# Turning a recurrence's state on ScalarE and VectorE in place of TensorE products, with the carried products one channel later

## The chip, the core and the metric

One core of a Trainium2 chip runs the whole program. The metric is the device time in microseconds. TensorE makes the matrix products, ScalarE (in code `act`), VectorE (`dve`) and GpSimd (`pool`) do the elementwise work, SyncE (`sp`) issues nearly all transfers. The engines run side by side and meet at semaphores. TensorE's granted clock is shown as a share of 2.4 GHz.

## The reference

The input `x` is 128 x 64 x 1024 (batch, channels, time). First comes a small network over the channels with weights chosen per batch row; then a long convolution over time in each of the 64 channels, whose kernel is that of a diagonal state-space model with 64 complex modes:

```python
h = einsum('bct,bch->bht', x * cmask, W_sess[ids]) + b_sess[ids]
x = x + (einsum('bht,hs->bst', gelu(h), W2) + b2) * tmask
dtA = (-exp(log_A_real) + 1j * A_imag) * exp(log_dt)[:, None]
Ct = (C[..., 0] + 1j * C[..., 1]) * (exp(dtA) - 1) / A
K = 2 * einsum('hn,hnl->hl', Ct, exp(dtA[:, :, None] * arange(1024))).real
y = irfft(rfft(x, 2048) * rfft(K, 2048))[..., :1024] + x * D
x = x + y * mask
```

## The kernel before

**Stage one** takes the batch in 64 pairs through the network and stores the result, `x1`, channel by channel in a scratch tensor. Beside it GpSimd computes the tables of the convolution for all channels, and near its end the short tables of channels 0 and 1.

**Stage two** takes the 64 channels one after the other (`h`; eight slots `s`, loop index `i`). The change is here. A channel's 128 x 1024 block is cut into four chunks of 256. The output of a chunk is its *own* part, a product with a Toeplitz matrix of the first 256 values of the kernel (`own`, 6 products), and a *carried* part, the effect of all earlier chunks. For the carried part there is a state per chunk boundary, c = 0, 1, 2: 128 rows (64 modes, real and imaginary) by 128 batch rows. State 0 comes from chunk 0 alone (`take_in`, 6 products with the table `in_tab`). State c is chunk c's own intake plus state c - 1 turned by a rotation with decay over one chunk, which before is 3 products with `turn_tab` (L1189). `carried` multiplies the states with `out_tab` (9 products). All products are f16 in three terms (high x high, high x low, low x high), so each operand exists as a high and a low half. A high half is a ScalarE copy with a scale (`split_u` L777, `split_in` L783, `split_state` L788), a low half a VectorE subtraction (L959, L967, L980); the high half of `out_tab` is made by GpSimd (L491) and its low half by VectorE (`split_out`, L975).

For each channel GpSimd makes `gen` (L486 twice, L487), from which come `out_tab` and, transposed by TensorE (`turn_gen`, L1166), `in_tab`; it also makes `turn_tab`. TensorE transposes the next channel's block in two halves q (`turn`, L1159). ScalarE scales a finished output bank (`unscale`, L794), and VectorE adds it into the block under the mask (`finish`, L990). SyncE then stores the block, loads the block seven channels on into the slot before, and the Toeplitz matrix four channels on.

The order on every engine is written out by hand. In one step TensorE runs: take-in 0, transposes q0 of the next channel, own 0, take-in 1 with the turn of state 0, `turn_gen` and transposes q1 of the next channel, own 1, take-in 2 with the turn of state 1, own 2 and 3, carried 1 to 3. ScalarE runs split_state 0, unscale of the channel before (second half), split_u q0, split_state 1, split_in, unscale (first half), split_u q1, split_state 2. VectorE follows it with the low halves and the two `finish`. State 0 lies in PSUM bank 6, which the transposed table shares; states 1 and 2 in bank 7.

A `sem_inc` on a counter named `..._passed` stands between some waits and the instruction that they guard.

Of the kernel before, what the change touches and what calls it, by code (L numbers as in the profile page):

```python
# [13 lines left out]
P = 128  # L14
# [10 lines left out]
def build_cond_residual(  # L25
# [56 lines left out]
    with ExitStack() as ctx:  # L82
# [58 lines left out]
        turn_c = sb("turn_c", [P, 2, H], F32)  # L141
        turn_t = sb("turn_t", [P, 2, H], F32)
        turn_hl = sb("turn_hl", [P, H, 2, 2], F16)
        ident2 = sb("ident2", [P, N], F16)
# [20 lines left out]
        turn_tab = sb("turn_tab", [P, 2, 2, P], F16)  # L165
        state = sb("state", [P, CHUNKS - 1, 2, B], F16)
# [69 lines left out]
        turn_made = sem("turn_made")  # L236
# [227 lines left out]
        def _(pool):  # L464
# [69 lines left out]
            scaled(ident2[:], ident[:, 0:N], 1.0)  # L534
            nc.gpsimd.memset(pow_c[:, :, 3, :], 1.0)
            link(nc.gpsimd.memset(pow_s[:, :, 3, :], 0.0))
            link(add(ident2[:], ident2[:], ident[:, N:P]))
# [85 lines left out]
            negated = lambda o, a, m: nc.gpsimd.tensor_scalar(o, a, m, -1.0, ALU.mult, ALU.mult)  # L623
            scaled(sm("p_top"), sm("er"), is_top[:, 0:1])
# [22 lines left out]
            scaled(turn_c[:, 0, :], whole_c, is_top[:, 0:1])  # L647
            scaled(turn_t[:, 0, :], whole_s, is_bottom[:, 0:1])
            scaled(turn_c[:, 1, :], whole_s, is_top[:, 0:1])
            link(scaled(turn_t[:, 1, :], whole_c, is_bottom[:, 0:1]))  # L650
            sub(turn_c[:, 0, :], turn_c[:, 0, :], turn_t[:, 0, :])
            link(add(turn_c[:, 1, :], turn_c[:, 1, :], turn_t[:, 1, :]))
            link(scaled(turn_c[:], turn_c[:], C_SCALE))
            link(scaled(turn_hl[:, :, 0, :].rearrange("p h k -> p k h"), turn_c[:], 1.0))
            link(scaled(turn_t[:], turn_hl[:, :, 0, :].rearrange("p h k -> p k h"), 1.0))
            link(sub(turn_hl[:, :, 1, :].rearrange("p h k -> p k h"), turn_c[:], turn_t[:]))
# [11 lines left out]
            def make_tables(i, s, first):  # L668
# [42 lines left out]
        def _(act):  # L711
# [12 lines left out]
            def evacuate_kernel():  # L724
                act.wait_ge(s_kmm, 1)
                nc.scalar.activation(k_raw[:], kpsum, ACT.Copy).then_inc(s_kraw, 1)
# [59 lines left out]
            def split_state(h, c):  # L786
                act.wait_ge(state_made, 3 * h + c + 1)
                nc.scalar.activation(state[:, c, 0, :], state_bank(c), ACT.Copy,  # L788
                                     scale=S_SCALE * UNSCALE).then_inc(state_hi_done, 1)

            def unscale(h, s, half):
                if half == 1:
                    act.wait_ge(conv_done, h + 1)
                nc.scalar.activation(y_bank(s, half), y_bank(s, half), ACT.Copy, scale=UNSCALE).then_inc(y_scaled, 1)  # L794

            def step2(i, first, last):
                for s in range(NX):
# [16 lines left out]
                    split_state(h, 2)  # L814
# [12 lines left out]
        def _(dve):  # L827
# [143 lines left out]
            def split_out(i, s):  # L971
                h = i * NX + s
                dve.wait_ge(out_hi_done, h + 1)
                dve.sem_inc(dve_passed, 1)
                V.scalar_tensor_tensor(out=out_tab[:, s % 2, 1, :], in0=gen[:, s % 2, 0, :], scalar=C_SCALE,  # L975
                                       in1=out_tab[:, s % 2, 0, :], op0=ALU.mult, op1=ALU.subtract).then_inc(out_split, 1)

            def split_state(h, c):
                dve.wait_ge(state_hi_done, 3 * h + c + 1)
                V.scalar_tensor_tensor(out=state[:, c, 1, :], in0=state_bank(c), scalar=S_SCALE * UNSCALE,  # L980
                                       in1=state[:, c, 0, :], op0=ALU.mult, op1=ALU.subtract).then_inc(state_split, 1)
# [10 lines left out]
            def step2(i, first, last):  # L992
                for s in range(NX):
# [4 lines left out]
                    split_state(h, 0)  # L998
# [12 lines left out]
                    if more:  # L1011
                        split_out(i + over, slot)

            def stage2():
# [7 lines left out]
                split_out(0, 0)  # L1022
# [252 lines left out]
```

## Time and profile before

| | |
|---|---|
| median of 3 runs | 623.41 us (622.37 to 624.12) |
| the profiled execution | 622.38 us, span 620.5 us |
| mean granted clock | 0.986 |
| busy: TensorE, VectorE, ScalarE, GpSimd | 93%, 70%, 65%, 72% of the span |
| stage two's channels | about 267 us to the end |
| transfers in stage two | out 3.0 us, block 5.2 us, Toeplitz 6.0 us from issue to landing |
| GpSimd idle between the first tables and the third gen | 56.8 us |

A row of the chain gives start, length and what ran; a row of the timeline gives start, length, engine, line, operation, output and inputs, count, and in brackets how long the engine was idle before and who released it. A merged row covers several instructions of one line.

### The profile page before, as it was taken

The page shows a single profiled execution, that of the slowest core. Times are in us where ns is not written, and L with a number is a line of the kernel's source. Part 1 is how long each engine was busy: PE and PEld are TensorE (multiplying, and loading weights), DVE is VectorE, ACT ScalarE, POOL GpSimd, SP SyncE. Part 2 cuts the span into 40 slices and gives each one's busy share as a digit, 9 for nine tenths or more (in the row PEclk, how much of TensorE's full clock was granted, in tenths as well). Part 3 has the DMA queues.
Part 4 walks back from the last instruction along what each step waited for, and adds up shares of the span by engine and source line. Part 5 has one row for each costly group of instructions (what it writes and reads, how often), then busy time and mean ns, then how long its engine had stood idle before and what let it go on. Part 6 is the DMA issues. An engine that isn't in the chain of part 4 may idle for free.

```text
span 620.5 us, 17218 instructions
## 1 busy us (share of the span) xinstructions
PE 579.8 (93%) x5744; PEld 411.1 (66%) x5745; DVE 436.9 (70%) x745; ACT 402.6 (65%) x703; POOL 443.9 (72%) x550
## 2 busy tenths in 40 slices
PE   6987999999898988389999999999999999999996
PEld 4222333332432322189999999999999999999995
DVE  5575778877687877347777777777777777777774
ACT  4898999898676777145555566655555665555553
POOL 3828999999989000228888888888888888888880
PEclk9998999999999999879999999999999999999999
DMA  6796989998979997765787788887777887777743
GB/s 183 230 303 202 310 286 318 286 320 286 295 202 309 295 312 204 240 239 176 212 222 214 216 226 227 221 219 208 219 207 223 223 224 224 212 212 214 217 127 137
DMA packets 63387, 145.83 MB, mean 235 GB/s; under 512 B 9323, under 2 KB 30582, under 8 KB 63350
## 3 DMA queue, kind: packets, MB, share of 16 engines
q1 hardware_dynamic: 62806, 145.10, 78.2%
q8 instruction: 20, 0.33, 0.2%
q10 hardware_dynamic: 544, 0.27, 0.2%
q14 instruction: 17, 0.14, 0.1%
HBM read 75.93 MB, written 67.27 MB: 231 GB/s over the span
## 4 chain that ended last, share of the span: by engine, by line
PE 65%; DMA 17%; SPq 10%; issue 3%; DVE 2%; ACT 2%; ACTq 0%; DVEq 0%
PE psum L1207 20%; DMA x_scratch<-xt 12%; PE psum L1184 11%; PE psum L1216 10%; PE psum L1159 9%; PE psum L1113 5%; PE psum L1189 3%; SPq L318 3%; PE psum L1101 3%; SPq L333 3%; PE psum L1166 2%; DMA xt<-in_x_dram 2%; SPq L313 2%; DVE xt L920 1%; SPq L325 1%
## 5 line engine op out<-in xcount | busy, mean ns | idle before, releaser
L1207 PE MATMUL psum<-toep,xs 128*128 128x256 f16 (+1 forms) x1536 | 158.8, 246 | 0.0
L736 ACT ACTIVATE hid<-psum,bias_all 128x1024 f32<-128x1024 f32 x128 | 135.5, 1109 | 30.0 <-PE psum L1103 29.9
L788 ACT ACTIVATE state<-psum 128x128 f16<-128x128 f32 x192 | 53.3, 278 | 144.3 <-PE psum L1184 128.7
L1207 PEld LDWEIGHTS psum<-toep,xs 128*128 128x128 f16 x1536 | 131.9, 98 | 10.5
L1113 PE MATMUL psum<-hid,w_sb 128*64 128x512 f32 x512 | 125.3, 607 | 8.6 <-DVE xt L920 4.3
L920 DVE SCALAR_TENSOR_TENSOR xt<-psum,b_col,xt 128x1024 f32<-128x1024 f32 x64 | 82.1, 1283 | 64.1 <-PE psum L1113 64.0
L959 DVE SCALAR_TENSOR_TENSOR xs<-psum,xs 128x512 f16<-128x512 f32 x128 | 88.5, 691 | 53.7 <-ACT xs L777 53.7
L486 POOL TENSOR_TENSOR gen<-far_u,near_c 128x512 f32 (+2 forms) x66 | 69.2, 1048 | 61.7 <-issue 56.8
L1101 PE MATMUL psum<-xs,w_tab 64*128 64x512 f16 x384 | 97.0, 387 | 12.6 <-ACT hid L736 12.3
L1184 PE MATMUL psum<-xs,in_tab 128*128 128x128 f16 x1152 | 96.3, 220 | 1.0 <-DVE xs L959 0.7
L1103 PE MATMUL psum<-xs,w_second 64*128 64x512 f16 x384 | 97.0, 388 | 0.0
L990 DVE COPY_PREDICATED xt<-iota_t,psum 128x512 f32<-128x512 int32 x128 | 94.4, 739 | 1.5 <-ACT psum L794 1.5
L1101 PEld LDWEIGHTS psum<-xs,w_tab 64*128 x384 | 31.8, 95 | 95.6 <-issue 67.3
L980 DVE SCALAR_TENSOR_TENSOR state<-psum,state 128x128 f16<-128x128 f32 x192 | 54.7, 285 | 53.0 <-ACT state L788 52.9
L912 DVE SCALAR_TENSOR_TENSOR xs<-xt,channel_scale,xs 128x1024 f16<-128x1024 f32 x64 | 91.4, 1428 | 0.3 <-issue 0.3
L487 POOL TENSOR_TENSOR gen<-gen,gen_t 128x512 f32<-128x512 f32 (+1 forms) x66 | 85.0, 1289 | 5.0
L1159 PE MATMUL psum<-ident,xt 128*128 128x128 f32 x512 | 78.8, 278 | 7.5 <-DMA xt<-xt 7.5
L1113 PEld LDWEIGHTS psum<-hid,w_sb 128*64 128x64 f32 x512 | 36.2, 138 | 73.1 <-issue 69.7
L486 POOL TENSOR_TENSOR turn_tab<-turn_hl,ident 128x256 f16<-128x256 f16 x64 | 39.3, 614 | 59.9 <-PE psum L1216 59.9
L777 ACT ACTIVATE xs<-psum 128x512 f16<-128x512 f32 x128 | 75.6, 590 | 9.8 <-PE psum L1159 9.8
L1184 PEld LDWEIGHTS psum<-xs,in_tab 128*128 128x128 f16 x1152 | 75.5, 98 | 3.0 <-issue 1.6
L794 ACT ACTIVATE psum<-psum 128x512 f32<-128x512 f32 x128 | 75.7, 592 | 1.7 <-PE psum L1216 1.7
(155 smaller groups left out, 767.1 us busy)
## 6 DMA issues: line engine op xcount, KB each, us to landing
xt<-in_x_dram SPq DMA_DIRECT2D x64, 512.0 KB, 5.2
x_scratch<-xt SPq DMA_DIRECT2D x128, 256.0 KB, 4.0
out_dram<-xt SPq DMA_DIRECT2D x64, 512.0 KB, 3.0
xt<-x_scratch SPq DMA_DIRECT2D x62, 512.0 KB, 5.3
toep<-k_halves SPq DMA_DIRECT2D x64, 128.0 KB, 6.0
w_second<-w_tab SPq DMA_DIRECT2D x64, 32.0 KB, 4.8
xt<-x_scratch SPq DMA_DIRECT2D x2, 448.0 KB
ws_raw<-in_L_cond_W_sess_dram ACTq DMA_DIRECT2D x1, 256.0 KB, 4.0
```

Source lines behind the costliest of these rows:

```text
L486: mul = lambda o, a, b: nc.gpsimd.tensor_tensor(o, a, b, ALU.mult)
L736: nc.scalar.activation(hid[:, s % 2, j, :], flat(hid_banks(s, j)), ACT.Gelu, bias=bias_all[:, bass.ds(2 * p + j, 1)], scale=UNSCALE).then_ ...
L912: V.scalar_tensor_tensor(out=xs[:, s % NS, 1, :], in0=xt[:, s, :], scalar=channel_scale[:, bass.ds(p, 1)], in1=xs[:, s % NS, 0, :], op0=AL ...
L920: V.scalar_tensor_tensor(out=xt[:, s, :], in0=flat(mlp_banks), scalar=b2_col[:, 0:1], in1=xt[:, s, :], op0=ALU.add, op1=ALU.add).then_inc( ...
L959: V.scalar_tensor_tensor(out=u_lo[:, s % 2, blocks, :].rearrange("p k b -> p (k b)"), in0=turn_bank(q), scalar=SCALE, in1=u_hi[:, s % 2, b ...
L990: V.copy_predicated(xt[:, s % NX, cols], mask[:, cols].bitcast(I32), backwards).then_inc(out_ready, 1)
L1101: M(hid_banks(s, 0)[:, bank, :], w_flat[:, bass.ds(at[s] + weight * HID, HID)], xs[0:H, s % NS, half, cols], start=n == 0, stop=n == 2)
L1103: ins = M(hid_banks(s, 1)[:, bank, :], w_second[H:P, s, weight, :], xs[H:P, s % NS, half, cols], start=n == 0, stop=n == 2)
L1113: ins = M(mlp_banks[j * H:(j + 1) * H, bank, :], w2_sb[:], hid[:, s % 2, j, bank * HALF:(bank + 1) * HALF], start=True, stop=True)
L1159: ins = nc.tensor.transpose(turn_bank(q)[:, b * P:(b + 1) * P], xt[:, s, k * P:(k + 1) * P], ident[:])
L1184: ins = M(state_bank(c), in_tab[:, s % 2, table, b, :], u_halves[half][:, s % 2, PER * c + b, :], start=b == 0 and n == 0, stop=c == 0 and ...
L1207: M(y[:, 0:CHUNK - b * P], u_halves[u][:, s % 2, PER * c + b, :], toep[:, s % NT, half, b * P:CHUNK], start=c % 2 == 0 and b == 0 and n == ...
```

## The change

The two turns of a state leave TensorE. For c = 0, 1, ScalarE copies each half of the rows of state c to the other half, multiplied by a value per row (`cross_state`, two instructions of 64 rows into the new tile `crossed`); VectorE computes state x value per row + `crossed` (`turn_state`) and adds that into state c + 1 in PSUM (`add_state`). `turn_tab` and its GpSimd instruction per channel go. The low half of `out_tab` moves from VectorE to GpSimd, as a plain subtraction, since the scale is now in the tables. TensorE's three take-ins stand together, and the carried products of a channel run in the next channel's step, behind its first transposes; the split states and `conv_done` (now counted twice a channel, for each half of the output) follow from that. The orders of ScalarE and VectorE change with it.

```diff
             def make_tables(i, s, first):
                 if not (first and s < 2):
                     pool.wait_ge(gen_turned, h - 1)
-                    pool.wait_ge(out_split, h - 1)
...
-                    pool.wait_ge(conv_done, h - 1)
-                pool.sem_inc(pool_passed, 1)
-                mul(turn_tab[:, at].rearrange("p f (k n) -> p (f k) n", n=N),
-                    turn_hl[:, bass.ds(h, 1)].rearrange("p a f k -> p (a f k)").unsqueeze(2).to_broadcast([P, 4, N]),
-                    ident2[:].unsqueeze(1).to_broadcast([P, 4, N])).then_inc(turn_made, 1)
+                    pool.wait_ge(conv_done, 2 * h - 2)
                 pool.wait_ge(gen_made, h + 1)
                 pool.sem_inc(pool_passed, 1)
-                scaled(out_tab[:, at, 0, :], gen[:, at, 0, :], C_SCALE).then_inc(out_hi_done, 1)
+                scaled(out_tab[:, at, 0, :], gen[:, at, 0, :], 1.0).then_inc(out_hi_done, 1)
+                pool.wait_ge(out_hi_done, h + 1)
+                sub(out_tab[:, at, 1, :], gen[:, at, 0, :], out_tab[:, at, 0, :]).then_inc(out_split, 1)
...
 # ScalarE
+            def cross_state(h, c):
+                if c == 0:
+                    act.wait_ge(state_made, 2 * h + 1)
+                else:
+                    act.wait_ge(state_summed, 2 * h + 1)
+                act.sem_inc(act_passed, 1)
+                nc.scalar.activation(crossed[0:N, c, :], state_bank(c)[N:P, :], ACT.Copy,
+                                     scale=rot_s[N:P, bass.ds(h, 1)])
+                nc.scalar.activation(crossed[N:P, c, :], state_bank(c)[0:N, :], ACT.Copy,
+                                     scale=rot_s[0:N, bass.ds(h, 1)])
...
-                    split_state(h, 0)
-                    if begun:
-                        unscale(h - 1, s - 1, 1)
-                    if more:
-                        split_u(i + over, slot, 0)
-                    split_state(h, 1)
-                    if more:
-                        split_in(i + over, slot)
-                    if begun:
-                        unscale(h - 1, s - 1, 0)
-                    if more:
-                        split_u(i + over, slot, 1)
-                    split_state(h, 2)
+                    cross_state(h, 0)
+                    split_state(h, s, 0)
+                    if more:
+                        split_u(i + over, slot, 0)
+                    cross_state(h, 1)
+                    split_state(h, s, 1)
+                    if begun:
+                        unscale(h - 1, s - 1, 1)
+                    split_state(h, s, 2)
+                    if more:
+                        split_in(i + over, slot)
+                        split_u(i + over, slot, 1)
+                    if begun:
+                        unscale(h - 1, s - 1, 0)
...
 # VectorE
+            def turn_state(h, c):
+                dve.wait_ge(state_hi_done, 3 * h + c + 1)
+                dve.sem_inc(dve_passed, 1)
+                V.scalar_tensor_tensor(out=turned_state[:, c, :], in0=state_bank(c), scalar=rot_c[:, bass.ds(h, 1)],
+                                       in1=crossed[:, c, :], op0=ALU.mult, op1=ALU.add).then_inc(state_turned, 1)
+            def add_state(h, c):
+                if c == 0:
+                    dve.wait_ge(state_made, 2 * h + 2)
+                dve.wait_ge(state_turned, 2 * h + c + 1)
+                V.tensor_tensor(state_bank(c + 1), state_bank(c + 1), turned_state[:, c, :], ALU.add).then_inc(state_summed, 1)
...
+                    turn_state(h, 0)
+                    add_state(h, 0)
+                    split_state(h, s, 0)
                     if more:
                         split_u(i + over, slot, 0)
-                    split_state(h, 1)
+                    turn_state(h, 1)
+                    split_state(h, s, 1)
+                    add_state(h, 1)
+                    if begun:
+                        finish(h - 1, s - 1, 1)
+                    split_state(h, s, 2)
                     if more:
                         split_in(i + over, slot)
-                    if begun:
-                        finish(h - 1, s - 1, 1)
-                    if more:
                         split_u(i + over, slot, 1)
-                    split_state(h, 2)
                     if begun:
                         finish(h - 1, s - 1, 0)
-                    if more:
-                        split_out(i + over, slot)
...
 # TensorE
             def turn_gen(i, s):
                 pe.wait_ge(gen_made, h + 1)
+                if not (isinstance(h, int) and h == 0):
+                    pe.wait_ge(state_turned, 2 * h - 1)
+                    pe.wait_ge(state_split, 3 * h - 2)
...
-                if c > 0:
-                    pe.wait_ge(state_split, 3 * h + c)
-                    for n, (table, half) in enumerate(TERMS):
-                        ins = M(state_bank(c), turn_tab[:, s % 2, table, :], state[:, c - 1, half, :],
-                                start=False, stop=n == 2)
-                ins.then_inc(state_made, 1)
+                if c != 1:
+                    ins.then_inc(state_made, 1)
...
-                    take_in(i, s, 0)
+                    for c in range(CHUNKS - 1):
+                        take_in(i, s, c)
                     if more:
                         turn(i + over, slot, 0, False)
+                    if begun:
+                        for c in range(1, CHUNKS):
+                            carried(i - 1 if s == 0 else i, (s - 1) % NX, c)
                     own(i, s, 0, first)
-                    take_in(i, s, 1)
                     if more:
                         turn_gen(i + over, slot)
                         turn(i + over, slot, 1, False)
-                    own(i, s, 1, first)
-                    take_in(i, s, 2)
-                    own(i, s, 2, first)
-                    own(i, s, 3, first)
                     for c in range(1, CHUNKS):
-                        carried(i, s, c)
+                        own(i, s, c, first)
```

Left out of the diff: GpSimd's setup (`rot_c`, `rot_s` in place of `turn_hl`, the scale moved into the tables and out again where ScalarE copies the kernel), and the indices of `state`, which is now double.

## Rows read from the trace of the kernel before

**Rows 1.** Windows of stage two: busy us of each engine, clock, DMA share, GB/s

```profile
400.00:500.00 100.00, 100.00 (x1242) 95.22 (x1241) 72.06 (x167) 59.54 (x151) 81.75 (x94) 1.00 0.79 220
```

**Rows 2.** Chain of waits through one channel of stage two: start, us, what

```profile
405.05 0.34 PE psum L1184 x6
405.39 0.44 PE psum L1159 x4
405.83 0.49 PE psum L1207 x6
...
406.66 0.17 PE psum L1189 x3
406.83 0.23 PE psum L1166 x2
...
409.48 0.98 PE psum L1216 x9
```

**Rows 3.** The page's costliest groups: busy us, mean ns, idle before

```profile
L736 ACT ACTIVATE hid<-psum,bias_all 128x1024 f32<-128x1024 f32 x128 | 135.5, 1109 | 30.0 <-PE psum L1103 29.9
...
L920 DVE SCALAR_TENSOR_TENSOR xt<-psum,b_col,xt 128x1024 f32<-128x1024 f32 x64 | 82.1, 1283 | 64.1 <-PE psum L1113 64.0
```

**Rows 4.** Timeline of ScalarE, in stage one and in one channel

```profile
19.26 2.12 ACT L736 ACTIVATE hid<-psum,bias_all 128x1024 f32<-128x1024 f32 x2 [1.08 <-PE psum L1103]
...
405.43 0.28 ACT L788 ACTIVATE state<-psum 128x128 f16<-128x128 f32 x1 [2.03 <-PE psum L1184]
405.60 0.59 ACT L794 ACTIVATE psum<-psum 128x512 f32<-128x512 f32 x1
406.12 0.59 ACT L777 ACTIVATE xs<-psum 128x512 f16<-128x512 f32 x1
...
407.09 0.38 ACT L783 ACTIVATE in_tab<-psum 128x256 f16<-128x256 f32 x1
407.37 0.59 ACT L794 ACTIVATE psum<-psum 128x512 f32<-128x512 f32 x1
```

**Rows 5.** Timeline of VectorE in the same channel

```profile
407.54 0.41 DVE L967 SCALAR_TENSOR_TENSOR in_tab<-psum,in_tab 128x256 f16<-128x256 f32 x1
407.88 0.74 DVE L990 COPY_PREDICATED xt<-iota_t,psum 128x512 f32<-128x512 int32 x1
408.51 0.69 DVE L959 SCALAR_TENSOR_TENSOR xs<-psum,xs 128x512 f16<-128x512 f32 x1
409.12 0.28 DVE L980 SCALAR_TENSOR_TENSOR state<-psum,state 128x128 f16<-128x128 f32 x1
409.31 0.74 DVE L990 COPY_PREDICATED xt<-iota_t,psum 128x512 f32<-128x512 int32 x1
```

**Rows 6.** Chain of waits at the end of the run

```profile
610.51 0.34 PE psum L1184 x6
...
612.53 0.14 issue
...
615.32 0.02 issue
615.34 0.59 ACT psum L794
...
616.06 0.40 DVE xt L990
```

**Rows 7.** Timeline of GpSimd in one channel

```profile
405.33 0.61 POOL L486 TENSOR_TENSOR turn_tab<-turn_hl,ident 128x256 f16<-128x256 f16 x1 [0.76 <-PE psum L1216]
406.02 0.41 POOL L491 TENSOR_SCALAR out_tab<-gen 128x256 f16<-128x256 f32 x1
```

**Rows 8.** Timeline of VectorE and GpSimd near the end of stage one

```profile
193.46 1.27 DVE L912 SCALAR_TENSOR_TENSOR xs<-xt,channel_scale,xs 128x1024 f16<-128x1024 f32 x1
193.59 1.41 POOL L491 TENSOR_SCALAR out_tab<-gen 128x256 f16<-128x256 f32 x1
```

**Rows 9.** Timeline of VectorE at 7 us: first rows 0 to 63, then 64 to 127

```profile
7.02 0.57 DVE L858 TENSOR_SCALAR channel_scale<-psum,chan_of_part 64x64 f32<-64x64 f32 x2
```

More of the change, by code:

```diff
@@ L164, in build_cond_residual @@
         in_tab = sb("in_tab", [P, 2, 2, PER, P], F16)
-        turn_tab = sb("turn_tab", [P, 2, 2, P], F16)
-        state = sb("state", [P, CHUNKS - 1, 2, B], F16)
+        crossed = sb("crossed", [P, CHUNKS - 2, B], F32)
+        turned_state = sb("turned_state", [P, CHUNKS - 2, B], F32)
+        state = sb("state", [P, 2, CHUNKS - 1, 2, B], F16)
         u_hi = xs[:, 0, :, :].rearrange("p s (k b) -> p s k b", b=P)
@@ L646, in _ @@
             whole_c, whole_s = tab_c[:, 4, :], tab_im[:, 4, :]
[L647 to L656, printed above, removed]
+            scaled(rot_c[:], whole_c, 1.0)
+            scaled(rot_s[:], whole_s, is_top[:, 0:1])
+            link(scaled(rot_t[:], whole_s, is_bottom[:, 0:1]))
+            link(sub(rot_s[:], rot_s[:], rot_t[:]))
             pool.wait_ge(s_small, 64)
@@ L725, in evacuate_kernel @@
                 act.wait_ge(s_kmm, 1)
-                nc.scalar.activation(k_raw[:], kpsum, ACT.Copy).then_inc(s_kraw, 1)
+                nc.scalar.activation(k_raw[:], kpsum, ACT.Copy, scale=1.0 / C_SCALE).then_inc(s_kraw, 1)
             def step(i, first, last, with_kernel=False):
@@ L784, in split_in, with split_state @@
                                      scale=SCALE).then_inc(in_hi_done, 1)
-            def split_state(h, c):
-                act.wait_ge(state_made, 3 * h + c + 1)
-                nc.scalar.activation(state[:, c, 0, :], state_bank(c), ACT.Copy,
+            def split_state(h, s, c):
+                if c == 2:
+                    act.wait_ge(state_summed, 2 * h + 2)
+                nc.scalar.activation(state[:, s % 2, c, 0, :], state_bank(c), ACT.Copy,
                                      scale=S_SCALE * UNSCALE).then_inc(state_hi_done, 1)
+            def cross_state(h, c):
[8 more added lines that the diff above has]
+                                     scale=rot_s[0:N, bass.ds(h, 1)])
             def unscale(h, s, half):
-                if half == 1:
-                    act.wait_ge(conv_done, h + 1)
+                act.wait_ge(conv_done, 2 * h + 2 - half)
                 nc.scalar.activation(y_bank(s, half), y_bank(s, half), ACT.Copy, scale=UNSCALE).then_inc(y_scaled, 1)
@@ L1176, in take_in @@
                     pe.wait_ge(u_split, 2 * h + 1)
-                elif c == 1:
-                    pe.wait_ge(turn_made, h + 1)
-                else:
+                if c == 1 and not (isinstance(h, int) and h == 0):
+                    pe.wait_ge(state_split, 3 * h)
+                if c == 2:
                     pe.wait_ge(u_split, 2 * h + 2)
-                    pe.wait_ge(state_split, 3 * h + 2)
                 for b in range(PER):
@@ L1215, in carried @@
                 for n, (half, u) in enumerate(TERMS):
-                    ins = M(chunk_of_y(s, c), state[:, c - 1, u, :], out_tab[:, s % 2, half, :],
+                    ins = M(chunk_of_y(s, c), state[:, s % 2, c - 1, u, :], out_tab[:, s % 2, half, :],
                             start=False, stop=c % 2 == 1 and n == 2)
-                if c == CHUNKS - 1:
+                if c % 2 == 1:
                     ins.then_inc(conv_done, 1)
@@ L1224, in step2 @@
                     more = not (last and over)
-                    take_in(i, s, 0)
+                    begun = not (first and s == 0)
+                    for c in range(CHUNKS - 1):
+                        take_in(i, s, c)
                     if more:
                         turn(i + over, slot, 0, False)
+                    if begun:
+                        for c in range(1, CHUNKS):
+                            carried(i - 1 if s == 0 else i, (s - 1) % NX, c)
                     own(i, s, 0, first)
-                    take_in(i, s, 1)
                     if more:
@@ L1247, in _ @@
             step2(CSTEPS - 1, False, True)
+            for c in range(1, CHUNKS):
+                carried(CSTEPS - 1, NX - 1, c)
 _INS = ['x', 'itok_B_0_7', 'itok_B_2182_4065', 'itok_B_78_3631', '_lenS', 'L0_cond_W_sess', 'L0_cond_b_sess',
```

31 lines of the change are left out of this document (12 added, 19 removed).

## The prediction

> **What bounds the kernel now.** I read the table of windows first. In stage two TensorE has no idle time: 100.00 of 100 us, at the full granted clock (2.4 GHz), while VectorE is busy for 72, ScalarE 60 and GpSimd 82 [rows 1]. The DMA engines are at 0.79 there, so a step shortened by some 6% takes them to 0.84, under what is needed to make them the bound.
>
> The second view is the chain of waits inside one channel. It stays on TensorE all the way, so that its pieces are what each group of products costs [rows 2]: 6 products that take the input in 0.34 us, 4 transposes 0.44, 6 own products 0.49, 3 state-turning products 0.17, the 2 transposes of the table 0.23, the 9 carried ones 0.98. One channel: 3 x 0.34 + 2 x 0.17 + 2 x 0.44 + 0.23 + 4 x 0.49 + 0.98 = 5.41 us, which is also the distance from 405.05 to 410.46. The change takes away the two groups of 0.17: TensorE alone would need 5.07. Whether it gets them depends on ScalarE and VectorE, which now make the states.
>
> **The change, part by part.** t is the time in one channel's step, from the end of the own products of the channel before. With TensorE never late its groups end at 0.34, 0.68 and 1.01 (take-in 0, 1, 2), 1.45 (transposes q0), 2.44 (carried, channel before), 2.93 (own 0), 3.16 (table turned), 3.60 (transposes q1), 5.07 (own 1 to 3).
>
> *Prices.* Spacings of neighbours with nothing between them: on ScalarE 0.17 us for 128 columns, 0.28 for 256, 0.52 for 512 [rows 4]; on VectorE 0.34 for the table split, 0.63 for a finish, 0.61 for split_u, 0.19 (I use 0.20) for a state split [rows 5]. The durations are longer: 0.28 for 128 columns on both, 0.59 and 0.69 for split_u. A consumer that waits starts 0.02 us after its producer's end (I use 0.03), 0.13 where a counter (sem_inc) stands between wait and instruction, and TensorE 0.14 after VectorE [rows 6].
>
> *The crossing*, a ScalarE copy of 64 rows to the other 64 with a scale per partition, is not in the trace. Nearest from below: the plain 128-column copy, 0.28 long at 0.17 spacing. For the scale per partition: copies go from 0.28 us at 128 columns to 0.59 at 512, which leads to 1.01 at 1024, and the one with an operand per partition takes 1.109 [rows 3, 4]: 0.10 more. Two of those fill 2.12 us [rows 4], so they too overlap by 0.10. I take 0.38 long, 0.27 spacing; the ends are 0.17, and 0.38 if they do not overlap. For VectorE's turn of the state I take the state split's 0.28 plus 0.05: by the same reasoning from 0.28 and 0.69, 1024 columns lead to 1.24, against 1.283 with such an operand [rows 3, 5]. It is spaced 0.25. The addition into PSUM I take at 0.28, spaced 0.20, as no row has VectorE writing there; 0.22 to 0.33 are its ends.
>
> *ScalarE and VectorE in one step.* The queues are strict, so this can be followed:
> - ScalarE: crossings 0 at 0.47 (0.34 + 0.13) and 0.74, split_state 0 at 1.01, ending 1.29.
> - VectorE: turn 0 at 1.42, ends 1.75; add 0 ends 2.06.
> - ScalarE: split_u q0 at 1.58 (transposes at 1.45), ends 2.17. Crossings 1 could follow at 2.10 but wait for add 0: 2.19 and 2.46. split_state 1 at 2.73, ends 3.01.
> - VectorE: split_u q0 2.20 to 2.89; turn 1 at 3.14, split 1 at 3.39, add 1 at 3.59, ends 3.87; finish at 3.79, split 2 at 4.42, table split at 4.62, free at 4.96.
> - ScalarE: split_state 2 at 3.90, table at 4.07, split_u q1 at 4.35, ends 4.94.
> - VectorE: split_u q1 at 4.97, ends 5.66. TensorE's take-in 2 of the next channel waits for it and can start at 5.80. Undisturbed it would start at 5.07 + 0.52 = 5.59.
>
> So a wait takes the place of part of what was removed: 0.21 us late. Behind it in TensorE's queue stand the transposes, and behind those the same chain again. As a loop, from the start of take-in 2 (0.52) through transposes q0, ScalarE's 0.52 + 0.27 + 0.27 + 0.28, 0.13, VectorE's 0.25 + 0.20 + 0.28, 0.03, ScalarE's 0.17 + 0.28 + 0.59, 0.03 + 0.69 and 0.14, it ends at 1.58 + 4.13 = 5.71: a period of 5.71 - 0.52 = 5.19. The loop through take-in 0 and add 0 spans two channels: from 0.34 to 5.80, then 4.89 of TensorE's own work to the next take-in 0 but one: (5.46 + 4.89) / 2 = 5.18. I take 5.20 us for a channel, 0.21 less than 5.41, of which TensorE idles 0.13.
>
> *Edits that I cost at nothing.* The carried products, moved behind the next channel's transposes, wait for splits that are two-thirds of a step old. own 0 waits for the finish of two channels back, which ends about 6.3 in the step before (1.1 in its own), against a need at 2.2. The two added waits of the table's transposes end at about 2.4 (split 0: 1.67 + 0.28, and the hand-over), before their turn at 2.8. The VectorE queue is free at 6.2 and its next turn comes at 6.6. If those covers were gone, each would cost its own lateness, up to 0.4 us a channel.
>
> *GpSimd.* A channel holds 5.41 us of its time with 0.76 idle [rows 7]. The turn table (0.61) goes, the low half (X) and one self-wait (0.08, from 405.94 to 406.02) come: 5.41 - 0.76 - 0.61 + 0.08 + X = 4.12 + X. For X I take 0.61, the turn table's, of the same size: 4.73, below 5.20. The upper bound is a GpSimd copy of this very size at 1.41 us, against 0.41 in stage two, while VectorE ran L912 [rows 7, 8]. Its wait (both halves of conv_done) holds the next gen behind it: the carried products end at 2.44, the tables follow to about 4.0, and gen is there 3.5 us later, at 2.4 of the next step at 5.07; the table's transposes want it at 2.8. That is the thinnest cover, 0.4 us.
> The Trainium skill (GPSIMD Engine Reference, Key points) has GpSimd contend with VectorE instructions that read two SBUF inputs or run in a two-port mode. L912 reads two, and the new turn and add read one beside PSUM: by that rule X stays near 0.61 and the sum stays, by the dilated row it would be 5.53 a channel.
>
> *Stage one.* GpSimd's setup loses about eight small operations and gains three; it ends well before the channels begin, and the idle time there (the table of the profile) covers either sign.
>
> **The sum**, against the profiled execution (622.38 us around a span of 620.5). Step 0 loses 0.98 (its carried products move on) and 0.49 (turn products, one group of them at half clock), and gains a stall of 0.20: -1.27. 62 steps at 5.20 in place of 5.41: -13.0. The last step: before 4.81 (610.51 to 615.32), with a stall on the third state [rows 6]; after, 3.97 + 0.98 = 4.95 of products and 0.39 for the last split (VectorE's 4.42 + 0.28, + 0.14, against 4.47): +0.53. Then the tail: the first half is unscaled while the last products run, so that the second is not queued behind it (0.52): -0.55. Together -14.3: 608.1 for that execution, which lies 1.0 below the median shown; against the median, 623.4 - 14.3 = 609.1.
>
> **The rivals.**
> 1. *TensorE stays without idle time.* The crossings cost what plain copies do (0.17 spacing): the loop shrinks by 0.20 to 4.99, and 5.07 rules: -21.1 in the middle, 601. For it: 64 rows are less data. Against: the duration follows the columns everywhere in these rows, and the loop has no slack for one hand-over more than I counted.
> 2. *The crossings are held.* On VectorE two instructions of 0.28 on different halves of the partitions took 0.57 together [rows 9], where neighbours on the same rows overlap by 0.09 [rows 5]. If ScalarE does so, each crossing and the split behind it start 0.38 apart: +0.22 on the loop, 5.41 a channel. The gain is gone, 622; with 0.03 of hand-over at each, 5.47 and 626. Against: it is another engine.
> The Trainium skill (VectorE: DVE Perf Modes, Two Vector instructions with no wait between them) gives this as a rule of the start quadrant, for Vector instructions; the row agrees for VectorE, and taken as it stands it leaves ScalarE's crossings, and the sum, as they are.
> 3. *Slower: GpSimd becomes the bound* at the low half of the out table. The price is X; it decides from 5.41 - 4.12 = 1.29 us. At 1.41 a channel takes 5.53, 62 x 0.12 - 1.3 = +6: 629. Against: every stage-two row of GpSimd is steady, and L912 ends with stage one.
>
> **How the numbers follow.** Forecast (5.12 to 5.3 a channel, 604 to 615): 0.48. Rival 1: 0.22. Rival 2: 0.20, of which 0.07 lands below 621.5, 0.10 within, 0.03 above. Rival 3 and the like: 0.10, nearly all slower. The least that a measurement tells from no change is 0.3%, 1.9 us. Faster 0.77, same 0.12, slower 0.11. The range, 600 to 622.5, takes in both ends of the crossing's spacing and leaves out what is slower and a little below 600.
>
> **What would show it.** Right: a step of 5.20 us; TensorE idle about 0.1 us a channel before take-in 2, released by VectorE's split_u; crossings 0.38 long, 0.27 apart; GpSimd idle 0.4. A step of 5.07 with no idle is rival 1. Crossings 0.38 apart are rival 2. A wait of the table's transposes for gen, and an X over 1, are rival 3. The forecast fails if the hand-overs differ from 0.13 and 0.14, as three of them lie on the loop, or if VectorE's writes into PSUM take longer than its reads.

## The result and the profile after

The changed kernel takes 661.3 us (660.0 to 662.15, 4 runs) against 622.9 for the kernel before: 1.0624 times as long, 95% interval 1.0584 to 1.0664. The forecast was 609.1 with a range of 600 to 622.5: the sign was wrong.

The windows view of stage two, as in [rows 1], with the columns TensorE, its weight loads, VectorE, ScalarE, GpSimd, clock, DMA share, GB/s:

```profile
400.00:500.00 100.00, 87.46 (x1005) 79.44 (x1004) 76.52 (x197) 76.25 (x200) 72.79 (x82) 1.00 0.72 190
```

TensorE is idle for 12.5 of 100 us, at the full clock. VectorE and ScalarE are not full either, at 77 and 76. No engine is the bound: something must be going round between them. A channel now has 61 matrix instructions, and 1005 fit into 100 us: 6.07 us a channel where the forecast had 5.20 and the kernel before 5.41.

The chain of waits through one channel, in the loop (start, us, what). In [rows 2] all of it was TensorE:

```profile
425.31 0.52 PE psum L1198 x6
...
425.93 0.05 ACTq L791
...
426.42 0.36 ACT crossed L793
426.79 0.28 ACT state L781
...
427.30 0.36 DVE turned_state L985
...
427.76 0.31 DVE psum L993
428.11 0.09 issue
428.20 0.37 ACT crossed L791
428.58 0.36 ACT crossed L793
428.96 0.28 ACT state L781
...
429.39 0.35 DVE turned_state L985
...
429.86 0.11 DVE psum L993
...
430.06 0.49 DVE xt L1002
...
430.68 0.15 DVE state L978
...
430.87 0.43 DVE in_tab L972
431.30 0.12 issue
431.42 0.52 PE psum L1198 x6
```

Read it from the last line up. Take-in 0 of a channel (431.42) starts 0.12 us after VectorE has split that channel's *input table* (L972). The table split stands in VectorE's queue behind split 2 (L978), which stands behind the finish (L1002), which stands behind add 1 (L993); and add 1 is the end of the whole chain of states, which began with take-in 0 at 425.31. That is a loop of 6.11 us with TensorE in it for 0.52. The table needs nothing of the states; only the order of two queues ties them together.

The same step on ScalarE's timeline:

```profile
426.04 0.36 ACT L791 ACTIVATE crossed<-psum,rot_s 64x128 f32<-64x128 f32 x1 [0.42 <-PE psum L1198]
426.42 0.36 ACT L793 ACTIVATE crossed<-psum,rot_s 64x128 f32<-64x128 f32 x1
426.79 0.28 ACT L781 ACTIVATE state<-psum 128x128 f16<-128x128 f32 x1
```

The crossings are 0.36 us long (forecast 0.38), but the second starts 0.38 after the first and the split 0.37 after the second, not 0.27. On [rows 4] each instruction started about 0.1 before the last one ended.

GpSimd, to set beside [rows 7]:

```profile
428.14 0.40 POOL L492 TENSOR_SCALAR out_tab<-gen 128x256 f16<-128x256 f32 x1 [1.51 <-PE psum L1226]
428.62 0.67 POOL L489 TENSOR_TENSOR out_tab<-gen,out_tab 128x256 f16<-128x256 f32 x1
```

It idles 1.51 us before the high half, and the low half takes 0.67 (forecast 0.61, with 1.29 as the point from which it would decide). GpSimd is no part of the loss.

One more thing is in the chain. It begins in channels that are written out ahead of the loop (0 to 7), and ends in such channels (56 to 63). Starts of take-in 0 and one hand-over there:

```profile
275.03 0.08 issue
275.11 0.36 ACT crossed L791
...
642.56 0.52 PE psum L1198 x6
...
648.41 0.52 PE psum L1198 x6
```

Written out, a channel takes 5.85 us, and the crossing starts 0.13 after take-in 0 ends (274.46 + 0.52 = 274.98). In the loop a channel takes 6.0 to 6.1 and the same hand-over is 0.21 (425.83 to 426.04). `ACTq L791` stands in the chain of the loop alone, after the wait and before the crossing; I read it as the register operation that works out the address of the channel's scale. The first turn has one too (0.23 from the split's end in the loop, 0.15 written out), and TensorE starts 0.12 after the table split in the loop, 0.05 written out. The second crossing and the second turn have none in the chain and start as soon in the loop as written out (after 0.13 and 0.15), although their addresses are in registers as well.

### The profile page after: what moved, and what is told of

The parts are those of the page before. It is cut to its first block, busy times and chain, and to the rows that moved or that the text cites. A ratio compares the mean times of both kernels' runs of the same rounds, so it can differ in the third digit from the quotient of the medians.

```text
span 660.0 us, 17161 instructions
## 1 busy us (share of the span) xinstructions
PE 574.6 (87%) x5360; PEld 390.2 (59%) x5361; DVE 483.3 (73%) x937; ACT 495.1 (75%) x959; POOL 440.3 (67%) x544
## 4 chain that ended last, share of the span: by engine, by line
DVE 25%; ACT 20%; PE 16%; issue 15%; DMA 12%; SPq 10%; ACTq 1%; DVEq 1%
DMA x_scratch<-xt 8%; ACT crossed L793 7%; DVE turned_state L985 7%; ACT state L781 6%; PE psum L1198 5%; DVE xt L1002 5%; PE psum L1125 5%; ACT crossed L791 5%; DVE psum L993 4%; PE psum L1113 4%; SPq L319 4%; DVE in_tab L972 4%; DMA xt<-in_x_dram 2%; SPq L334 2%; DVE state L978 2%
## 5 line engine op out<-in xcount | busy, mean ns | idle before, releaser
L1217 PE MATMUL psum<-toep,xs 128*128 128x256 f16 (+1 forms) x1536 | 147.9, 246 | 0.0
L1217 PEld LDWEIGHTS psum<-toep,xs 128*128 128x128 f16 x1536 | 129.0, 98 | 11.0
L1198 PE MATMUL psum<-xs,in_tab 128*128 128x128 f16 x1152 | 76.3, 221 | 45.4 <-DVE in_tab L972 44.7
L985 DVE SCALAR_TENSOR_TENSOR turned_state<-psum,rot_c,crossed 128x128 f32<-128x128 f32 x128 | 44.9, 351 | 83.4 <-ACT state L781 83.4
L1198 PEld LDWEIGHTS psum<-xs,in_tab 128*128 128x128 f16 x1152 | 65.3, 98 | 56.6 <-issue 44.8
L492 POOL TENSOR_SCALAR out_tab<-gen 128x256 f16<-128x256 f32 x64 | 26.0, 407 | 104.6 <-PE psum L1226 104.2
L1002 DVE COPY_PREDICATED xt<-iota_t,psum 128x512 f32<-128x512 int32 x128 | 93.4, 731 | 0.1
L791 ACT ACTIVATE crossed<-psum,rot_s 64x128 f32<-64x128 f32 x128 | 46.7, 364 | 56.9 <-DVE psum L993 31.2
L798 ACT ACTIVATE psum<-psum 128x512 f32<-128x512 f32 x128 | 77.3, 605 | 0.1
```

The lines of the kernel that those rows point to most:

```text
L985: V.scalar_tensor_tensor(out=turned_state[:, c, :], in0=state_bank(c), scalar=rot_c[:, bass.ds(h, 1)], in1=crossed[:, c, :], op0=ALU.mult, ...
L1002: V.copy_predicated(xt[:, s % NX, cols], mask[:, cols].bitcast(I32), backwards).then_inc(out_ready, 1)
L1198: ins = M(state_bank(c), in_tab[:, s % 2, table, b, :], u_halves[half][:, s % 2, PER * c + b, :], start=b == 0 and n == 0, stop=b == PER - ...
L1217: M(y[:, 0:CHUNK - b * P], u_halves[u][:, s % 2, PER * c + b, :], toep[:, s % NT, half, b * P:CHUNK], start=c % 2 == 0 and b == 0 and n == ...
```

## The experiments

Times are medians against runs of the kernel before on the same chip.

**The table split moved forward.**

```diff
 # ScalarE
                     split_state(h, s, 1)
+                    if more:
+                        split_in(i + over, slot)
                     if begun:
                         unscale(h - 1, s - 1, 1)
                     split_state(h, s, 2)
                     if more:
-                        split_in(i + over, slot)
                         split_u(i + over, slot, 1)
 # VectorE
                     add_state(h, 1)
+                    if more:
+                        split_in(i + over, slot)
                     if begun:
                         finish(h - 1, s - 1, 1)
                     split_state(h, s, 2)
                     if more:
-                        split_in(i + over, slot)
                         split_u(i + over, slot, 1)
```

> The changed kernel with one thing moved: ScalarE and VectorE split the next channel's input table before the second half is unscaled and before state 2 is split, no longer behind them. Theory A (order: in the changed kernel a channel's period, 6.10 us, is the chain take-in 0, state 0, state 1, state 2, table split, take-in 0 of the next channel): that loop is cut, and the next ones, over split 2 and split_u q1, give 5.5 to 5.6 us a channel, 625 to 630 us, with TensorE now waiting for split 2 and split_u q1 in front of take-in 1 and 2. Theory B (ScalarE and VectorE simply carry too much work): nothing moves, about 661 us.

Measured: 628.3 us, 1.0093 times the kernel before (1.0065 to 1.0121), 33 less than the changed kernel. Its waits from 300 to 600 us (who waited for whom, total us, times, longest):

```profile
PEld psum L1200 <- DVE xs L965: 14.4, 55, 0.3
PEld psum L1200 <- DVE state L979: 6.1, 25, 0.3
```

Theory A. One split moved in two queues gives back 33 of the 38 us lost. The wait for the table is gone from the list. What TensorE still waits for is split_u (L965), the wait that the prediction had worked out, and in front of take-in 1 split 2 (L979), a wait that it does not list. A channel takes 5.51 us (2656 instructions from 320 to 560 us, at 61 a channel), still 0.31 above the forecast.

**Crossings that start at the same rows.**

```diff
-                nc.scalar.activation(crossed[0:N, c, :], state_bank(c)[N:P, :], ..., scale=rot_s[N:P, ...])
-                nc.scalar.activation(crossed[N:P, c, :], state_bank(c)[0:N, :], ..., scale=rot_s[0:N, ...])
+                nc.scalar.activation(crossed[0:N, c, :], state_bank(c)[0:N, :], ..., scale=rot_s[0:N, ...])
+                nc.scalar.activation(spare[0:N, c, :], state_bank(c)[0:N, :], ..., scale=rot_s[0:N, ...])
```

> The changed kernel, but both crossings copy rows 0 to 63 to rows 0 to 63 (the second into a spare tile; rows 64 to 127 of the crossed tile are zero, so the rotation is left out in part). Same number, size and operands of instructions; only the partitions where they start no longer alternate. Theory A (an instruction of ScalarE that starts at other partitions than the one before is held until that one has ended): crossings 0.27 us apart in place of 0.37, the split 0.27 behind, four such spacings on the loop, period 5.65 to 5.75 us, 633 to 640 us. Theory B (64 rows or the scale per row give the 0.37): spacing and time stay, 661 us.

**Straight halves**: rows 0 to 63 to rows 0 to 63, then rows 64 to 127 to rows 64 to 127.

```diff
-                nc.scalar.activation(crossed[0:N, c, :], state_bank(c)[N:P, :], ..., scale=rot_s[N:P, ...])
-                nc.scalar.activation(crossed[N:P, c, :], state_bank(c)[0:N, :], ..., scale=rot_s[0:N, ...])
+                nc.scalar.activation(crossed[0:N, c, :], state_bank(c)[0:N, :], ..., scale=rot_s[0:N, ...])
+                nc.scalar.activation(crossed[N:P, c, :], state_bank(c)[N:P, :], ..., scale=rot_s[N:P, ...])
```

> The changed kernel, but the first crossing copies rows 0 to 63 to rows 0 to 63 and the second rows 64 to 127 to rows 64 to 127 (the exchange of the halves is left out). Theory A (it is the change of the starting partition from one instruction to the next): crossings 0.36 to 0.37 us apart still. Theory C (it is reading one half and writing the other within an instruction): 0.27 apart. Of the time: with A the first crossing is not held behind the split before it, which changes little, 655 to 661 us; with C 635 to 640 us.

Measured: 631.5 us with the same rows and 664.2 us with straight halves (one run each). ScalarE's timeline with the same rows:

```profile
426.01 0.36 ACT L792 ACTIVATE crossed<-psum,rot_s 64x128 f32<-64x128 f32 x1 [0.41 <-PE psum L1200]
426.28 0.35 ACT L794 ACTIVATE spare<-psum,rot_s 64x128 f32<-64x128 f32 x1
426.53 0.26 ACT L782 ACTIVATE state<-psum 128x128 f16<-128x128 f32 x1
```

And with straight halves:

```profile
422.74 0.36 ACT L791 ACTIVATE crossed<-psum,rot_s 64x128 f32<-64x128 f32 x1 [0.42 <-PE psum L1198]
423.11 0.36 ACT L793 ACTIVATE crossed<-psum,rot_s 64x128 f32<-64x128 f32 x1
423.49 0.28 ACT L781 ACTIVATE state<-psum 128x128 f16<-128x128 f32 x1
```

Theory A in both. The crossings are equally long (0.36, 0.35 for the second copy of the same rows) in all three kernels; crossing, crossing and split follow 0.27 and 0.25 apart when all start at row 0, and 0.37 and 0.38 when the start alternates between rows 0 and 64, crossed or straight. So it is not the exchange within an instruction that costs, but the change of start from one to the next. It is enough that the written rows change: in the changed kernel the second crossing reads from row 0 and writes from row 64, the split behind it reads and writes from row 0, and it starts 0.37 later all the same. The address registers are not the cause either, as the written-out channels have the same spacing (275.11 to 275.48). Per state that is 0.52 in place of 0.75, and the split is 0.02 shorter, twice on the loop: about 0.5 us a channel, more than the 0.40 expected, as the time is (30 us, where 21 to 28 were expected). The straight halves are above the 655 to 661 expected because stage two began 3.0 us later in that execution (270.7 against 267.7); stage two itself takes 391.6 us, against 392.3 in the changed kernel.

The Trainium skill (VectorE: DVE Perf Modes, Two Vector instructions with no wait between them) states for Vector instructions that one whose input or output starts in another group of 32 partitions than the last one's is held until all earlier ones have finished. [rows 9] agree for VectorE, and these two runs show the same on ScalarE for a start at row 0 or 64.

In channels written out, the same-rows kernel shows the loop over the table split without held crossings and without register addresses:

```profile
281.09 1.18 PE psum L1200 x18
...
286.05 0.34 DVE in_tab L974
286.39 0.05 issue
286.44 1.18 PE psum L1200 x18
```

It takes 5.35 us, and take-in 0 still comes right behind the table split (L974). The first part of its chain runs over the transposes and split_u q0, which is done about when add 0 is; from the crossings of state 1 on it is the chain shown above.

**The kernel before without its turn products.**

```diff
-                                start=b == 0 and n == 0, stop=c == 0 and b == PER - 1 and n == 2)
+                                start=b == 0 and n == 0, stop=b == PER - 1 and n == 2)
                 if c > 0:
                     pe.wait_ge(state_split, 3 * h + c)
-                    for n, (table, half) in enumerate(TERMS):
-                        ins = M(state_bank(c), turn_tab[:, s % 2, table, :], state[:, c - 1, half, :],
-                                start=False, stop=n == 2)
```

> The kernel before without the six turn products of a channel (states 1 and 2 lack what is carried over; all splits, tables and waits stay). Theory A: what the removed products are worth while nothing takes their place is TensorE's 0.34 us a channel: period 5.07 us, TensorE still without idle time, about 601 us. Theory B: VectorE and ScalarE would have held the kernel near its old period anyway: TensorE idles and the time is over 612 us.

Measured: 605.2 us (one run), 4 more than expected, TensorE never idle:

```profile
400.00:500.00 100.00, 100.00 (x1199) 94.02 (x1197) 75.86 (x176) 61.02 (x159) 86.18 (x99) 1.00 0.80 234
```

1199 instructions at 61 a channel are 5.09 us; from 320 to 560 us there are 2866, which makes 5.11. Theory A: what the change takes off TensorE was priced nearly rightly, at 0.34 us a channel where 0.30 came. The third take-in, which keeps its wait for the split of state 1, takes 0.37 us in the loop in place of 0.34 and 0.45 in channels written out, and that is most of the 4 us. The products are worth 18 us, if what replaces them stays off the path.

**The carried products back in their own step.**

```diff
-                    if begun:
-                        for c in range(1, CHUNKS):
-                            carried(i - 1 if s == 0 else i, (s - 1) % NX, c)
                     own(i, s, 0, first)
...
                     for c in range(1, CHUNKS):
                         own(i, s, c, first)
+                    for c in range(1, CHUNKS):
+                        carried(i, s, c)
```

> The changed kernel with the carried products back at the end of their own channel's step, behind own 3. Theory A (the loop over the table split sets the period; the carried products are filling only): 6.0 to 6.2 us a channel, 655 to 668 us, no better than the changed kernel. Theory B (moving the carried products, with unscale and finish behind them, is what made it slow): clearly faster, under 645 us.

Measured: 665.7 us (one run), the time of theory A: undoing the move of the carried products does not help. The mechanism that theory A named is not the one here, though. The loop is another one, in which TensorE's transposes of the table wait for the split of state 0 (L978), so this run alone does not show that the move cost nothing in the changed kernel; that rests on its chain, where no carried product stands, and on the 33 us that the table split gave back.

```profile
PE psum L1181 <- DVE state L978: 39.0, 45, 0.9
```

**The low half of the out table on GpSimd, in the kernel before.**

```diff
                 scaled(out_tab[:, at, 0, :], gen[:, at, 0, :], C_SCALE).then_inc(out_hi_done, 1)
+                pool.wait_ge(out_hi_done, h + 1)
+                sub(out_tab[:, at, 1, :], gen[:, at, 0, :], out_tab[:, at, 0, :]).then_inc(out_split, 1)
...
-                    if more:
-                        split_out(i + over, slot)
```

> The kernel before with only the low half of the out table made by GpSimd (a plain subtraction that leaves out the scale) in place of VectorE. GpSimd then has 0.76 us idle less about 0.75. Theory A (costs nothing, as costed): 5.41 us a channel, 621 to 625 us. Theory B (GpSimd becomes the bound by a little): 5.45 to 5.6 us, 626 to 635 us.

Here the low half leaves out its scale. Measured: 622.3 us, 1.0002 times the kernel before (0.9976 to 1.0028). Theory A. GpSimd's timeline shows how near it was, with no idle time in the channel at all:

```profile
424.76 0.61 POOL L486 TENSOR_TENSOR turn_tab<-turn_hl,ident 128x256 f16<-128x256 f16 x1
425.46 0.41 POOL L491 TENSOR_SCALAR out_tab<-gen 128x256 f16<-128x256 f32 x1
425.95 0.68 POOL L488 TENSOR_TENSOR out_tab<-gen,out_tab 128x256 f16<-128x256 f32 x1
```

**The changed kernel with ScalarE's and VectorE's loops written out.**

```diff
-            with act.Fori(1, CSTEPS - 1) as i:
+            for i in range(1, CSTEPS - 1):
...
-                with dve.Fori(1, CSTEPS - 1) as i:
+                for i in range(1, CSTEPS - 1):
```

> The changed kernel, with the loops of ScalarE and VectorE over channels 8 to 55 written out, so that no address has to be worked out in a register between a wait and the crossing or the turn behind it. Theory A (in the changed kernel the period is 5.85 us in the written-out channels 0 to 7 and 56 to 63 and 6.10 in the loop, because each hand-over to an instruction with a register address takes 0.2 us and not 0.12): 5.85 everywhere, 48 x 0.25 = 12 us less, 647 to 651 us. Theory B (the longer programs cost as much in fetching): 655 us or more.

Measured: 655.6 us (2 runs), 5.7 less, about half of what theory A expected, and in the range that theory B named (655 or more). Take-in 0 of a channel and of the next, in the stretch that was a loop:

```profile
423.64 0.52 PE psum L1198 x6
...
424.20 0.08 issue
...
429.44 0.12 issue
429.56 0.45 PE psum L1198 x5
```

The trace shows theory A's mechanism: the hand-over to the crossing is back at 0.12 us, and a channel takes 5.92. It is not 5.85, since TensorE kept its loop: it starts 0.12 after the table split there, 0.05 in written-out channels (`280.25 0.05 issue` in the changed kernel's chain). A channel of the changed kernel's loop takes 6.08 on average, so that 48 x 0.16 = 7.7 us are gained. Against that, stage two began 1.6 us later in this execution (269.32 against 267.74), within what its start differs from one execution to another (263.7 to 270.7 in those of this study), and three channels took 0.2 to 0.4 us more, together 0.9; in one of them VectorE stood still for 0.47 us ahead of a turn where it otherwise takes 0.10, waiting for nothing that the profile shows. That leaves 5.2, against 5.5 between the two profiled executions. Whether fetching the longer programs made those three channels late, which is theory B's mechanism, is not shown.

**Another order for all of it.** No instruction is added or left out.

```diff
 # TensorE
-                    for c in range(CHUNKS - 1):
-                        take_in(i, s, c)
+                    take_in(i, s, 0)
                     if more:
                         turn(i + over, slot, 0, False)
                     if begun:
-                        for c in range(1, CHUNKS):
-                            carried(i - 1 if s == 0 else i, (s - 1) % NX, c)
+                        for c in (1, 2):
+                            carried(i - 1 if s == 0 else i, (s - 1) % NX, c)
+                    for c in (1, 2):
+                        take_in(i, s, c)
+                    if begun:
+                        carried(i - 1 if s == 0 else i, (s - 1) % NX, 3)
 # ScalarE: cross 0, split 0, split_u q0, unscale 1, cross 1, split 1,
 #          split_in, split_u q1, unscale 0, split 2
 # VectorE: turn 0, add 0, split 0, split_u q0, finish 1, turn 1, split 1,
 #          split_in, add 1, split_u q1, split 2, finish 0
```

> The changed kernel, all of its instructions, in another order on three engines. TensorE: take-in 0, transposes q0, carried 1 and 2, take-in 1 and 2, carried 3, then as before. ScalarE: crossings 0, split 0, split_u q0, unscale second half, crossings 1, split 1, table split, split_u q1, unscale first half, split 2. VectorE: turn 0, add 0, split 0, split_u q0, finish second half, turn 1, split 1, table split, add 1, split_u q1, split 2, finish first half. Theory A (the loss lies in what stands between the state chain and the splits that TensorE waits for): with the table split ahead of add 1 and take-in 1 and 2 later, every loop is worked out at or under 5.20 us with the prices of the changed kernel (crossings held 0.37 apart): 5.10 to 5.20 us a channel, 603 to 610 us, faster than before. Theory B (the states on ScalarE and VectorE cannot be had under the old period at these prices): 5.4 us or more, 622 us and above.

> new_order with both crossings on rows 0 to 63 (the second into a spare tile, the other rows zero; the rotation is left out in part), so that none is held. Theory A: TensorE alone bounds it, 5.07 to 5.10 us a channel, 601 to 604 us; what new_order takes above that is the price of the held crossings. Theory B (something else than the chain of states holds new_order): the same time as new_order.

Measured: new_order 604.7 us, 0.9726 times the kernel before (0.9696 to 0.9755): faster than both. With the same rows 602.5 us (one run). The chain of new_order has nothing but TensorE in it:

```profile
421.69 0.34 PE psum L1199 x6
422.02 0.44 PE psum L1172 x4
422.47 0.66 PE psum L1227 x6
423.12 0.67 PE psum L1199 x12
423.79 0.33 PE psum L1227 x3
424.12 0.49 PE psum L1218 x6
424.61 0.33 PE psum L1182 x2
```

Theory A. The same instructions at the same prices, the held crossings and the slow hand-overs among them, cost little once almost nothing that TensorE waits for stands behind them. One wait is left inside: the two transposes of the table (L1182) take 0.33, where [rows 2] have 0.23, as they wait for the split of state 0. With the same rows this is gone. The windows of new_order and of new_order_same_rows:

```profile
400.00:500.00 100.00, 100.00 (x1183) 93.82 (x1182) 86.87 (x235) 87.12 (x232) 85.41 (x98) 1.00 0.79 229
400.00:500.00 100.00, 100.00 (x1202) 94.81 (x1201) 88.16 (x237) 81.67 (x238) 87.22 (x100) 1.00 0.81 233
```

That is 5.16 and 5.07 us a channel. From take-in 0 of channel 0 to the end stage two takes 337.4 and 332.3 us, so the held crossings still cost about 5 us here. The times differ by 2.2 only: stage two began 3.0 us later in the one execution with the same rows, and 602.5 lies inside the spread of new_order's six (601.8 to 605.95).

**The same with the transposes q1 ahead of the table's.**

```diff
                     if more:
-                        turn_gen(i + over, slot)
                         turn(i + over, slot, 1, False)
+                        turn_gen(i + over, slot)
```

> new_order with TensorE's transposes q1 ahead of the two transposes of the table, which in new_order take 0.33 us in place of 0.23 because they wait for the split of state 0. Theory A (that wait is all that new_order has above TensorE's own work): 5.07 to 5.09 us a channel in place of 5.17, 5 to 6 us less than new_order: 598 to 601 us. Theory B (the later table split delays take-in 0 by as much): the same as new_order, 603 to 606 us.

Measured: 601.2 us, 0.9655 times the kernel before (0.9627 to 0.9683). Window and chain:

```profile
400.00:500.00 100.00, 100.00 (x1206) 94.87 (x1204) 88.13 (x237) 88.98 (x237) 86.77 (x100) 1.00 0.82 232
```

```profile
423.55 0.45 PE psum L1172 x4
424.00 0.22 PE psum L1182 x2
```

Theory A by the trace: 0.22 for the table's transposes, and 61 instructions in 5.06 to 5.08 us. The time is just above the 598 to 601 expected, and 3.5 us less than new_order where 5 to 6 were; stage two itself is 6.0 us shorter than in new_order's profiled execution (331.4 against 337.4). This is the best version of the study. It is bound by TensorE again, with ScalarE, VectorE and GpSimd at 87 to 89 of 100 us.

## Why the prediction was wrong

**What bounds the kernel before, and what the products are worth**: right. TensorE was the bound, and the products were put at 0.34 us a channel; leaving only them out gave 0.30 (5.11 us, 605 us).

**The step that failed: which wait ends a channel.** The prediction worked the two queues out to the instruction and had the table split at 4.62 on VectorE, ending at 5.04. It then asked when take-in 2 could start (split_u q1, 5.80 against 5.59), worked out the two loops that end in this wait, and took them for the longest. Take-in 0 waits for the table split. Its first product starts at 4.91 when undisturbed (0.16 before the step begins), and 5.04 + 0.14 = 5.18 is 0.27 later than that. This loop gives 5.34 us a channel by the prediction's own times, not 5.20, and 5.35 was measured where crossings are not held and addresses fixed (the same rows, in channels written out). It is also the worse one to miss, for the whole chain of states lies on it, both crossings and both turns. Moving the table split alone gave back 33 us.

That step is not all of it. With the table's wait gone the kernel takes 628.3 us, still above the range: the loop over split_u q1, put at 5.19, holds the mis-sized prices below as well, and the wait of take-in 1 for split 2, which the prediction does not list, adds 6 us of waiting from 300 to 600 us.

**The crossings' spacing**: mis-sized. 0.27 was taken and 0.38 named as the end; 0.37 and 0.38 were measured. That is rival 2's mechanism, which I gave 0.20 because its row was another engine's. The two states together: 2 x (0.75 - 0.54) = 0.42 us, which makes 5.34 into 5.76. The written-out channels take 5.85. The rest there is small: the turn at 0.35 and the add at 0.30 (forecast 0.33 and 0.28), and a hand-over of 0.10 from the first turn to its add where 0.03 was taken.

**The hand-overs**: mis-sized. The 0.13 came from [rows 6], the last channels, which are written out. The loop's are 0.21 at the first crossing, and the first turn and TensorE lose 0.08 and 0.07 in the same way; the second crossing and the second turn lose nothing. Together that is 0.23 of the 0.25 us between 5.85 and 6.10. With two loops of three written out 0.18 of it goes.

The three terms and the small rest: 5.20 + 0.14 (the missed wait) + 0.42 + 0.09 (the rest) + 0.25 = 6.10, within 0.01 of the channel shown. Over 62 channels 0.90 is 56 us, of which 16 channels pay 0.25 less, 52 in sum: 609 + 52 = 661. The rest is what was left over, so that the sum tests the sizes of the terms and not that there is no other one.

**Edits costed at nothing**: no carried product stands in the chain of the changed kernel, and with them back in their own step it is no faster (665.7); the low half on GpSimd is free even in the kernel before (1.0002). Its size was 0.67, inside the ends given. **The rivals**: the one on the slower side named GpSimd, and the range held no case in which two of the named things come together. Rival 2 was put at 5.41 us a channel, the period of the kernel before; on the missed loop, where its 0.11 counts four times and not twice, it gives 5.34 + 0.44 = 5.78.

## What to carry to other kernels

When work moves off the bound engine into a chain across others, list every wait of the bound engine and work out a loop for each; the longest need not be the one whose operand looks latest. What a queue holds behind a long chain is made late by it, even when it has nothing to do with the chain: first ask which instructions could stand ahead. And read hand-over times from the same kind of place, in a loop if the chain will run in one.

## What the runs showed of the hardware

- ScalarE, like VectorE, starts an instruction only when the one before has ended, if their starting rows differ: 0.36 us long, 0.37 to 0.38 apart with starts at 0 and 64 in turn, 0.25 to 0.27 apart with all at 0. It held equally whether an instruction crossed the halves or not, and also where only the written rows started elsewhere (the split behind the second crossing). On VectorE two instructions of 0.28 on different halves took 0.57 [rows 9].
- Where a register operation stood in the chain between a wait and the instruction behind it, 0.21 us passed from the producer's end on ScalarE and 0.23 on VectorE, against 0.13 and 0.15 with a fixed address (both behind a counter). The second crossing and turn of a channel, with register addresses too, did not pay it.
- VectorE's addition with input and output in PSUM takes 0.30 us for 128 columns, between the split of a state (0.28) and the turn (0.35).
